# Gating logits transposed from an SBUF copy in place of a second product, and maxima that read the copy

## What was changed

A ScalarE activation (raw) copies bank 2, the logits, into an SBUF tile lr that lies in the space of kvT, a tile that is no longer used at this point. LOGT becomes four transposes of that copy, in place of two times one product over 512 columns, and stands behind the first half of the slots in TensorE's order. The comb maxima and subtraction of VectorE read the copy in place of bank 2. The semaphores of the two maxima become one.

```diff
--- before.py
+++ after.py
@@ -512,6 +512,7 @@
     sr = sb("sr", [P, 2, GQ])
     sqj = kp[:, :, :, :].rearrange("p t h m -> p (t h m)")[:, 0:2 * GQ * XW].rearrange("p (b q d) -> p b q d", b=2, q=GQ)
     xnT = [fs[i][0:F, :, :, :].rearrange("p r a n -> p (r a n)") for i in two]
+    lr = kvT[:, :, :].rearrange("p b x -> p (b x)")[:, 0:4 * P].rearrange("p (t n) -> p t n", t=4)
     yn = [qp[i][:, :, :, :, :, :].rearrange("p c g r b n -> p (c g r b n)")[:, 0:2 * GQ * D] for i in two]
 
     s_init = sem("at_init")
@@ -523,7 +524,8 @@
     s_hb, s_h2 = sem("hb_ready"), [sem(f"h2_stored{i}") for i in two]
     h_bs, h_mv, h_ve, h_f, h_xc, h_xn = (sem(n) for n in ("h_bs", "h_mv", "h_ve", "h_f", "h_xc", "h_xn"))
     t_mm, t_ev, l_mm, lT_mm = sem("xnT_mm"), sem("xnT_ev"), sem("logits_mm"), sem("logitsT_mm")
-    c_mx, c_sub, d_mx, d_sub = sem("c_max"), sem("c_sub"), sem("d_max"), sem("d_sub")
+    l_cp = sem("logits_copied")
+    l_mx, c_sub, d_sub = sem("gate_max"), sem("c_sub"), sem("d_sub")
     cT_mm, dT_mm, c_exp, d_exp = sem("cT_mm"), sem("dT_mm"), sem("c_exp"), sem("d_exp")
     sl_half = sem("sl_half")
     sl_mm, sl_sq, sl_r, sl_y = sem("sl_mm"), sem("sl_sq"), sem("sl_r"), sem("sl_y")
@@ -711,14 +713,16 @@
             ins.then_inc(l_mm, 1)
 
         def LOGT(i):
+            pe.wait_ge(l_cp, i + 1)
             if i:
                 pe.wait_ge(d_exp, i)
-            for c in two:
-                ins = mm(bank[3], phiT[:, c, :], xnT[i % 2][:, 512 * c:512 * c + 512], start=c == 0, stop=c == 1)
+            for t in range(4):
+                ins = tr(bank[3][:, t * P:(t + 1) * P], lr[:, t, :], ident)
             ins.then_inc(lT_mm, 1)
 
         def CT(i):
             pe.wait_ge(c_sub, i + 1)
+            pe.wait_ge(l_cp, i + 1)
             for t in range(4):
                 ins = tr(bank[2][:, t * P:(t + 1) * P], lc[:, t, :], ident)
             ins.then_inc(cT_mm, 1)
@@ -758,8 +762,9 @@
         for i in range(NI):
             if i + 1 < NI:
                 LOG(i + 1)
+            SLOTS(i, 0)
+            if i + 1 < NI:
                 LOGT(i + 1)
-            SLOTS(i, 0)
             if i + 2 < NI:
                 XNT(i + 2)
             if i + 1 < NI:
@@ -863,10 +868,10 @@
                 y_(m, 1)
 
         def comb(i):
-            b = bank[2].rearrange("p (t n) -> p t n", t=4)
-            dve.wait_ge(l_mm, i + 1)
-            v.reduce_max(mx[:, :], b, AX.X).then_inc(c_mx, 1)
-            dve.wait_ge(c_mx, i + 1)
+            b = lr[:, :, :]
+            dve.wait_ge(l_cp, i + 1)
+            v.reduce_max(mx[:, :], b, AX.X).then_inc(l_mx, 1)
+            dve.wait_ge(l_mx, 2 * i + 1)
             if i:
                 dve.wait_ge(cT_mm, i)
             v.tensor_tensor(lc[:, :, :], b, mx[:, :].unsqueeze(2).to_broadcast([P, 4, P]), ALU.subtract).then_inc(c_sub, 1)
@@ -875,8 +880,8 @@
             dve.wait_ge(lT_mm, i + 1)
             for b in two:
                 ins = v.reduce_max(md[:, b, :], bank[3][:, b * S:(b + 1) * S].rearrange("p (r q w) -> p q r w", r=R, q=GQ), AX.XY)
-            ins.then_inc(d_mx, 1)
-            dve.wait_ge(d_mx, i + 1)
+            ins.then_inc(l_mx, 1)
+            dve.wait_ge(l_mx, 2 * i + 2)
             if i:
                 dve.wait_ge(dT_mm, i)
             for b in two:
@@ -990,6 +995,15 @@
                 act.wait_ge(lT_mm, i - 1)
             f(xnT[i % 2], pair[0][0:F, :], ACT.Copy).then_inc(t_ev, 1)
 
+        def raw(i):
+            act.wait_ge(l_mm, i + 1)
+            if i == 0:
+                act.wait_ge(kt_mm, NI)
+            else:
+                act.wait_ge(lT_mm, i)
+                act.wait_ge(c_sub, i)
+            f(lr[:, :, :].rearrange("p t n -> p (t n)"), bank[2], ACT.Copy).then_inc(l_cp, 1)
+
         def comb(i):
             act.wait_ge(cT_mm, i + 1)
             if i >= 2:
@@ -1012,10 +1026,13 @@
             ins.then_inc(sl_sq, 1)
 
         xnT_(0)
+        raw(0)
         xnT_(1)
         comb(0)
         disp(0)
         for i in range(NI):
+            if i + 1 < NI:
+                raw(i + 1)
             ss_(i, 0)
             if i + 1 < NI:
                 comb(i + 1)
```

## The computation

```python
xn = _l2norm(x) * scale * gamma_in
xg = xn.reshape(b, G, g, d)                       # groups of 64 tokens
phi = _l2norm(slots1) * scale
logits1 = jnp.einsum('bGgd,esd->bGges', xg, phi)
disp1 = jax.nn.softmax(logits1, axis=2)           # over the tokens of a group
comb1 = jax.nn.softmax(logits1.reshape(b, G, g, E1 * S1), -1)   # over the 128 slots
slots = jnp.einsum('bGgd,bGges->bGesd', xg, disp1)
yn = _l2norm(slots) * scale * gamma2[None, None, :, None, :]
```

## The kernel as it stood

| | |
|---|---|
| time, median of 3 runs | 1548.31 us (1547.55 to 1549.18) |
| profiled execution: its own time, its span | 1550.71 us, 1548.9 us |
| gating stage in the trace | about 438 to 598 us of the span |
| TensorE, VectorE, ScalarE, GpSimd busy, 550 to 580 us | 29.59, 17.85, 15.35, 7.03 of 30 us |
| granted TensorE clock, 440 to 450 us, and 450 to 580 us | 0.75, 1.00 |
| the second product (line 717), four matmul records, first and later iterations | 3.62 us, 1.88 us |

### Its profile

One profiled execution on the slowest core, in us unless ns is written; L12 is line 12 of the kernel. 1 busy time (PEld: TensorE's weight loads), 2 busy tenths in 40 slices (PEclk: granted clock), 3 DMA queues, 4 the chain that ended last, 5 costly groups with the idle time before them and its releaser, 6 DMA issues. The chain is left out here.

```text
span 1548.9 us, 26798 instructions
## 1 busy us (share of the span) xinstructions
PE 1359.6 (88%) x9528; PEld 1086.0 (70%) x9528; DVE 901.4 (58%) x1847; ACT 700.7 (45%) x1480; POOL 424.6 (27%) x343
## 2 busy tenths in 40 slices
PE   4389999999889995789999999999999999999844
PEld 2266666666667773578878878888888788887633
DVE  7637767777766563755655546647456566473234
ACT  5366555565425542454543544535545445353100
POOL 3604334443442221222222232222222322221100
PEclk9999999999989995999999999999999999999977
DMA  2000000000003325032442522523526225336887
GB/s 39 0 1 22 22 21 12 22 22 22 22 23 127 115 110 189 14 98 82 125 126 72 166 74 81 168 79 90 152 71 174 76 80 157 81 91 189 249 275 259
DMA packets 150887, 146.95 MB, mean 95 GB/s; under 512 B 9553, under 2 KB 145842, under 8 KB 150802
## 3 DMA queue, kind: packets, MB, share of 16 engines
q1 hardware_dynamic: 146450, 139.53, 30.2%
q10 hardware_dynamic: 4352, 6.29, 1.1%
HBM read 91.26 MB, written 41.94 MB: 86 GB/s over the span
## 5 line engine op out<-in xcount | busy, mean ns | idle before, releaser
L1864 POOL TENSOR_TENSOR x_w1l<-x_w1r,x_w1h 128x1024 fp32r<-128x1024 f32 x64 | 151.9, 2373 | 375.7 <-ACT x_w1h L1760 375.7
L1822 ACT ACTIVATE x_gl<-pair,x_b1T 128x512 f32<-128x512 f32 x128 | 88.0, 687 | 252.4 <-PE pair L1509 251.4
L1684 DVE SCALAR_TENSOR_TENSOR x_av<-pair,x_b1T,x_gl 128x512 f32<-128x512 f32 x128 | 95.8, 750 | 160.9 <-ACT x_gl L1822 160.9
L1525 PE MATMUL pair<-x_w2r,x_av 128*128 128x192 f32 x1024 | 177.9, 327 | 6.9 <-DVE x_av L1684 6.3
L1525 PEld LDWEIGHTS pair<-x_w2r,x_av 128*128 128x128 f32 x1024 | 167.0, 190 | 15.1 <-DVE x_av L1684 8.0
L1505 PE MATMUL pair<-x_sAh,x_w1h 128*128 128x512 f32 x256 | 113.3, 442 | 9.9 <-POOL x_w1l L1864 7.0
L817 DVE RECIPROCAL a_rden<-a_den 96x512 f32<-96x512 f32 x32 | 107.0, 3343 | 2.7 <-ACT a_den L960 2.7
L1506 PE MATMUL pair<-x_sAl,x_w1h 128*128 128x512 f32 x256 | 101.1, 395 | 0.0
L1508 PE MATMUL pair<-x_sB,x_w1h 128*128 128x512 f32 x256 | 100.8, 394 | 0.0
L1507 PE MATMUL pair<-x_sAh,x_w1l 128*128 128x512 f32 x256 | 100.7, 393 | 0.0
L1509 PE MATMUL pair<-x_sB,x_w1l 128*128 128x512 f32 x256 | 100.4, 392 | 0.0
(11 more groups left out here) (212 smaller groups left out, 3002.9 us busy)
## 6 DMA issues: line engine op xcount, KB each, us to landing
x_w1r<-in_L_ffn_w SPq DMA_DIRECT2D x64, 256.0 KB, 3.2
x_w1r<-in_L_ffn_w SPq DMA_DIRECT2D x128, 128.0 KB, 3.1
yn_d<-a_qp SPq DMA_DIRECT2D x16, 768.0 KB, 3.4
x_w2r<-in_L_ffn_w SPq DMA_DIRECT2D x32, 384.0 KB, 3.3
x_oS<-x_os SPq DMA_DIRECT2D x128, 96.0 KB, 2.2
c_o2b<-o_d SPq DMA_DIRECT2D x16, 768.0 KB, 9.8
arena<-yn_d SPq DMA_DIRECT2D x14, 768.0 KB, 6.6
h_d<-a_h SPq DMA_DIRECT2D x16, 384.0 KB, 2.4
```

The costliest lines, as they stand in the source:

```text
L1525: ins = mm(out, av[:, (NHC * e + h) % (NHC + 2), cols], w2r[e % 2][:, h, :], start=h == 0, stop=h == NHC - 1)
L1684: v.scalar_tensor_tensor(av[:, n % (NHC + 2), :], bank[n % 2][:, :], b1T[:, c:c + 1], gl[n % 2][:, :], ALU.add, ALU.mult).then_inc(u_act, 1)
L1822: f_(gl[n % 2][:, :], bank[2 + n % 2][:, :], ACT.Gelu_apprx_tanh, bias=b1T[:, c:c + 1]).then_inc(u_gl, 1)
L1864: p.tensor_tensor(w1l[j % 2][:, :, :, :].rearrange("p a c n -> p (a c n)"), w1r[j % 2][:, :, :, :].rearrange("p a c n -> p (a c n)"), w1h[ ...
```

## Timing with the edit

The edit cost 2.1% of the run time.

| | before | after |
|---|---|---|
| time, median | 1547.93 us (1544.26 to 1549.18, 4 runs) | 1581.49 us (1573.59 to 1586.35, 4 runs) |
| profiled execution: span | 1548.9 us | 1579.9 us |
| first transposes of the experts (start) | 605.92 us | 634.77 us |

The ratio after to before is 1.0213, with a 95% interval of 1.0178 to 1.0248: slower by about 34 us in the medians (the interval is clear of 1; whether the loss is above 2% it leaves open). Of the 31.0 us between the two profiled spans, 28.9 us are there when the experts start, so the loss is made in the gating.

A forecast was written before the change was run, and what follows sets the result against it. TensorE's issue bound the gating before, the latency of the chain after. Periods +4.3 us, less 1.3 and about 1 us at the opening, gave +2 us; clock falls added +4 us: 1554 us, range 1544 to 1578.

The forecast's parts named there:

- TensorE's issue was the bound before: Gating stage, 16 iterations of 9.23 us: TensorE issues without a gap; the change cuts its work by some 1.3 us to 7.95.
- The copy and VectorE's order make the chain from logits to slots the new bound: Gating: chain grows from 6.61 to about 7.2 us, period to about 9.54 us; +4.3 us over 14 iterations.
- The opening gains 2.3 us: First gating iteration: no earlier slots to scale gains 1.3 us; opening product at half clock gives back about 1 us.
- The clock may fall inside the gating: Gating logits and slots take twice as long, 2 to 4 us per iteration struck; even chance, +4 us in likeliest case.
- The strongest way to the other side: Gating: VectorE's chain lets go sooner, period falls to TensorE's 7.95 us, about 1529 us; chance for faster 0.13.

## Afterwards

### Why the time came out above the forecast

The change removed one of two products in each of 16 gating iterations, and with it 1.3 us of TensorE's work per iteration. It made the kernel slower by about 34 us (1581.49 against 1547.93 us). The main cause is a wait: in the periods at full clock TensorE now waits 1.63 us for the scaled slots, and in five of fourteen periods its granted clock falls behind that wait from 1.00 to 0.50 (2.4 to 1.2 GHz) for 13.7 us. Two runs show it. With the changed kernel's wait filled by two useless products the clock held and it took 1552.32 us. With VectorE's scaling of the slots moved ahead of the dispatch maxima, so that nothing waited, the clock held and it took 1528.55 us.

The difference of the two traces adds up. A period runs from one second half of the slots to the next; the 14 periods end at 583.50 us before and at 611.83 us after:

| part, profiled executions | us |
|---|---|
| opening of the gating, up to the first second half of the slots (454.54 to 452.47) | -2.1 |
| 14 periods, longer by the wait (9.66 in place of 9.21 us, the mean before with a shorter last one) | +6.3 |
| five of them at half clock (72.1 us in place of 5 x 9.66) | +23.8 |
| the other nine, above 9.66 us | +0.3 |
| end of the gating, up to the first transposes of the experts | +0.5 |
| all that follows | +2.1 |
| sum (1579.9 less 1548.9 is 31.0) | +30.9 |

Point by point:

- TensorE's issue was the bound before, and the change takes 1.3 us a period from it. Right. With the wait taken out, the period was 7.96 us (499.63 to 507.59), where 7.95 was forecast.
- The copy and VectorE's order make the chain from logits to slots the new bound, 7.2 us long, with a period of 9.54 us and a wait of about 1.6 us. Right in kind, and 0.12 us short: 7.32, 9.66 and 1.63 us were measured. That it came so near is in part luck, for two errors nearly cancel. The copy was put in with its full 0.60 us; with the copy alone in the old kernel the chain was 6.84 us in place of 6.61, only 0.23 us longer. The other 0.48 us had no term: the new transposes stand behind the first half of the slots, and the dispatch maxima wait 0.40 us for them.
- The opening gains 2.3 us. The measured 2.1 us is near it, but one pair of traces does not prove it: with only the copy put into the old kernel, the opening ended 1.4 us earlier too (453.13 in place of 454.54 us), as its second product ran mostly at full clock (2.23 us in place of 3.62).
- The clock may fall inside the gating, at even chances, at 2 to 4 us for an iteration struck, and +4 us in the likeliest case for a few such falls. This is the step that failed. The sign and the mechanism were named, but the term was mis-sized. A struck period took 14.3 to 14.6 us in place of 9.66, so a fall costs 4.8 us, and there were five: 23.8 us. Two things were missed. The wait comes back from period to period: of eight waits of 1.63 us, five were followed by a fall. And a fall far outlasts the wait that brings it: here 13.7 us, more than a whole period at full clock, so that logits, slots and transposes all ran at half clock. The rows before could have warned of both. The fall that was read as lying just behind the gating (585 us) lies inside it: the last two halves of the slots start at 587.49 and 591.25 us and took 3.38 us each, at half clock. And at the opening of the gating the clock stood at 0.50 for 13 us on end, as the row below the list shows.
- The strongest way to the other side, 1529 us if VectorE lets go sooner, did not come with the change; it needed one more move in VectorE's order, the scaling ahead of the dispatch maxima. With it the time was 1528.55 us.

The kernel before at the opening of its gating, in one window (TensorE busy 11.89 of 13 us, granted clock 0.50):

```profile
432.00:445.00 13.00, 11.89 (x38) 9.07 (x39) 8.21 (x31) 1.02 (x1) 4.64 (x5) 0.50 0.09 32
```

The Trainium skill says in "TensorE: Matmul & The Clock Gate", section "A second HAM failure mode: psum-queue depth-cycling", that many short idle spells between groups of matmuls can make the clock swing between its two levels. The trace agrees: eight waits of 1.63 us, and five falls to 0.50. The Trainium skill says in the same page, "Part 1: The HAM clock gate", that activity releases the throttle. The trace agrees only in part: the clock rose again at about 486.2 us, but of 473 to 485 us TensorE's records fill 11.9 us, and the clock stayed at 0.50.

The wait is not the whole of it. With a wait of 1.65 us put into the old kernel, where the second product is still there, the trace had five falls too, but each of 3.4 us and at a cost of 1.6 us. (That kernel took 1581.05 us, mostly because its period grew from 9.23 to 10.97 us.) So the wait brings the falls in either kernel, and something in which the changed kernel differs makes each four times as long. What that is stays open. The missing product is one candidate, though at the opening of the gating the old kernel, with that product in it, also stood at half clock for 13 us. The shorter period (9.66 against 10.97 us) is another. The place of the fall in the period is a third: in the changed kernel it came among the slots (products over 32 partitions), and in the other just as the logits began. No run held two of these fixed and moved the third. The runs of the changed kernel spread over 13 us. A varying number of falls could do that, but it is not shown: only one run was traced, and the runs with the wait filled spread over 12 us as well.

### What to carry to other kernels

Before work is taken from a saturated TensorE, follow the chain that was just shorter than it: here it had 0.3 us of slack a period, the work removed was worth 1.3 us, and the change made the chain itself 0.7 us longer, so the period grew by 0.4 us and TensorE waited for the rest. A wait of TensorE that returns from period to period is to be priced with the clock as well: here it cost nearly four times as much through half clock (23.8 us) as through the longer period (6.3 us). The remedy was free: put the consumer that TensorE waits for ahead of work on the same engine that nobody waits for yet (53 us, from 1581.49 to 1528.55).

### What the runs showed of the hardware that I had not expected

- The clock stayed at 0.50 for 13.7 us though TensorE's records fill 11.9 of the 12 us from 473 to 485. In the kernel with the second product and nearly the same wait (1.65 us) it came back after 3.4 us.
- Adding useless products of 896 columns to each of 13 periods made the program about 29 us faster (1552.32 against 1581.49 us).
- Without the second product and without the wait, TensorE's clock was 1.00 from 450 to 560 us, through the whole of its steady gating. So a period of 128-column transposes, 128-column products and products over 32 partitions held the clock here, as long as it had no wait in it.
